# One block for setup and main work, gathers from the index table itself, edges three iterations behind nodes, and edge attributes copied in 50 pieces

**Profile.** How to read it: one execution, slowest core, us unless ns; L and a number is a source line. 1 busy time by engine, 2 the same in 40 slices (tenths; PEclk the granted TensorE clock), 3 DMA queues, 4 the chain that set the end, 5 groups by cost and what they waited for, 6 DMA issues and landing times.

```text
span 1501.1 us, 21349 instructions
## 1 busy us (share of the span) xinstructions
PE 1019.5 (68%) x5699; PEld 765.9 (51%) x5699; DVE 1102.9 (73%) x3789; ACT 780.3 (52%) x2168; POOL 1106.5 (74%) x992
## 2 busy tenths in 40 slices
PE   0778777777777745655564686775777766767774
PEld 0556665655555534655554454444544444445543
DVE  2989998999899997888889655565565655665562
ACT  0798998998889985666565232222222222222221
POOL 5777777777777605777777678887887878877885
PEclk9999998999999977676765698998898988898897
DMA  8477777787777744655554333333333333333332
GB/s 267 136 230 227 232 235 216 230 248 215 231 218 230 226 170 126 184 174 181 172 173 151 96 48 51 53 51 46 51 52 51 52 51 48 51 52 51 51 41 27
DMA packets 177732, 202.55 MB, mean 135 GB/s; under 512 B 22191, under 2 KB 130739, under 8 KB 177483
## 3 DMA queue, kind: packets, MB, share of 16 engines
q1 hardware_dynamic: 119305, 122.62, 25.5%
q0 software_dynamic: 56496, 71.62, 24.8%
q10 hardware_dynamic: 1810, 6.93, 1.5%
HBM read 90.62 MB, written 109.66 MB: 133 GB/s over the span
## 4 chain that ended last, share of the span: by engine, by line
POOL 39%; issue 23%; DMA 20%; DVE 11%; PE 4%; ACT 2%; POOLq 0%; DVEq 0%; ACTq 0%
POOL out_dram L1164 16%; POOL XE L1149 7%; DMA out_dram<-BD,sx 7%; POOL out_dram L1106 4%; DMA XE<-out_dram,ixs 3%; POOL XE L433 3%; POOL R L433 3%; POOL XN L433 3%; POOL O L433 3%; DVE st L543 2%; DMA XE<-in_x_dram,ix 2%; DMA XE<-in_x_dram 2%; DVE BD L578 1%; DMA out_dram<-BD 1%; DVE st L548 1%
## 5 line engine op out<-in xcount | busy, mean ns | idle before, releaser
L1106 POOL DMA_INDIRECT out_dram<-BD,sx x196 | 204.2, 1042 | 116.9 <-issue 60.8
L1278 DVE TENSOR_SCALAR XN<-bank,bwc 128x128 f32<-128x128 f32 x196 | 55.2, 345 | 254.9 <-PE bank L1418 254.9
L1149 POOL DMA_INDIRECT XE<-out_dram,ixs x196 | 196.5, 1003 | 61.8 <-issue 58.8
L704 ACT ACTIVATE BD<-BD,nmr,rstd 128x128 f32<-128x128 f32 x392 | 170.9, 489 | 48.5 <-DVE nmr L564 48.5
L1045 PE MATMUL bank<-BD 128*128 128x128 f32 x392 | 112.3, 383 | 118.6 <-DVE BD L923 118.6
L1164 POOL DMA_INDIRECT out_dram<-BS,sx x100 | 161.6, 1616 | 40.5 <-issue 32.4
L1164 POOL DMA_INDIRECT out_dram<-TS,sx x96 | 154.4, 1608 | 37.8 <-issue 27.9
L1397 PE MATMUL bank<-ident,XE 128*128 128x128 f32 x196 | 40.7, 343 | 177.2 <-DMA XE<-out_dram,ixs 177.2
L778 PE MATMUL bank<-wes,TS 128*128 128x132 f32 x392 | 100.7, 340 | 80.3 <-ACT TS L715 80.0
L1045 PEld LDWEIGHTS bank<-BD 128*128 128x128 f32 x392 | 88.5, 278 | 130.0 <-issue 130.0
L766 PE MATMUL bank<-ident,BD 128*128 128x128 f32 x588 | 105.4, 290 | 60.3 <-DVE BD L557 60.0
(11 more groups left out here) (238 smaller groups left out, 3197.3 us busy)
## 6 DMA issues: line engine op xcount, KB each, us to landing
out_dram<-BD SPq DMA_DIRECT2D x96, 512.0 KB, 3.1
base_rows<-BD SPq DMA_DIRECT2D x49, 256.0 KB, 4.2
BD<-base_rows SPq DMA_DIRECT2D x49, 256.0 KB, 3.4
H<-BD SPq DMA_DIRECT2D x49, 256.0 KB, 3.2
XE<-in_x_dram SPq DMA_DIRECT2D x13, 512.0 KB
BD<-bond_rows SPq DMA_DIRECT2D x49, 128.0 KB, 2.1
bond_rows<-in_edge_attr_dram ACTq DMA_DIRECT2D x1, 6250.0 KB, 24.3
XN<-in_x_dram SPq DMA_DIRECT2D x12, 512.0 KB, 6.1
```

Of the source, the lines that this page charges most:

```text
L704: last = nc.scalar.activation(OT[u][:, g, w:w + D], OT[u][:, g, w + D:w + 2 * D], ACT.Relu, bias=nmr[:, slot, t:t + 1], scale=rstd[:, slot ...
L1106: pool.indirect_dma_start(out, bass.IndirectOffsetOnAxis(sx[:, u, c:c + 1], 0), RO4[u][:, c, :], None, bounds_check=lim, oob_is_err=False) ...
L1149: pool.indirect_dma_start(XS4[u][:, c, :], None, halves, bass.IndirectOffsetOnAxis(ixs[:, u, c:c + 1], 0), bounds_check=None, oob_is_err=F ...
```

**Old kernel.**

| what | us |
|---|---|
| median of three runs | 1502.82 |
| the profiled execution itself | 1502.9 |
| its span in the profile | 1501.1 |
| first statistics of the rows stage (L543) start | 36.8 |
| last gather of the rows stage starts | 519.4 |
| last group taken by DVE (L578) ends | 544.1 |
| first and last scatter of the sums stage (L1106) start | 576.5 and 840.3 |
| first fetch (L1149) and last add (L1164) of the messages stage start | 845.1 and 1493.8 |

**Reference program.**

```python
h = relu(layernorm(x))
# layer 0: attention over the edges that end in a node, plus a linear map of every node
hs = (h @ W_embed).reshape(n, 4, 32)
z = dot_src[src] + dot_dst[dst]              # logits, one per edge and head
prob = exp(leaky(z) - m[dst]) / denom[dst]
x = x + (segment_sum(hs[src] * prob, dst) + h @ W_lin + bias)
# layer 1: a small network on every edge, summed at its row
h = relu(layernorm(x))
messages = relu(concat([h[row], h[col], bond]) @ W1 + b1) @ W2 + b2
messages = messages * sigmoid(bond @ Wa + ba)
x = x + (h + segment_sum(messages, row))
```

**Patch.** All of setup moves into the one block (`setup_*`, called ahead of `rows_*` on each engine); the sorting path stays, for unsorted edges, and the first gathers are made again there. What else is new in setup: the node loads of iterations 0 to 3 follow the index loads on SP; `gidx` is written ahead of the order check, and POOL issues the eight gathers of the first edge iteration as soon as it is written; the biases are loaded first on ACT's queue and split between the check's steps.

In the rows stage an iteration `it` now holds the nodes of iteration `it` and the edges of iteration `it - 3` (`AHEAD`), so it runs 52 times (`STOP`): 0 to 2 with nodes alone, 3 to 48 with both, 49 to 51 with edges alone. The copies into `ix4`, `sx` (in the sums stage) and `ixs`, with their waits, are gone: the indirect DMAs take their indices from `gidx` and `sidx`. The attribute copy becomes 50 pieces of 500 edges, one after the node load of each iteration on SP's queue. The masks and scatter indices are computed in iteration 0, the logit weights in iteration 1. The last nodes' stores are cut into partitions 22 to 31 and 32 to 127.

```diff
+        AHEAD = 3
+        STOP = ITS + AHEAD
+        def edge_gathers(pool, it, landed):
+            for c in range(G4):
+                if it >= AHEAD + 4:
+                    pool.wait_ge(out_taken, G4 * (it - 4) + c + 1)
+                for s in range(2):
+                    pool.indirect_dma_start(XA[it % 4][:, c, SRC - s, :], None, x,
+                                            bass.IndirectOffsetOnAxis(gidx[:, edge(it, c), s:s + 1], 0),
+                                            bounds_check=None, oob_is_err=False).then_inc(landed[c], 16)
...
+        def setup_sync(sp):
...
+            for it in range(4):
+                load_nodes(sp, it)
...
+            flag = sp.value_load(unsorted[0:1, 0:1], min_val=0, max_val=1)
+            with sp.If(flag > 0):
...
-                act.wait_ge(order_known, 1)
-                act.dma_start(bonds[0:E, :].rearrange("e c -> (e c)").rearrange("(a m) -> a m", a=P),
-                              bond.rearrange("e c -> (e c)").rearrange("(a m) -> a m", a=P)).then_inc(bond_rows, 16)
...
+            pool.wait_ge(ix_known, 1)
+            edge_gathers(pool, AHEAD, [ld_xe[AHEAD % 4][c] for c in range(G4)])
+            pool.wait_ge(order_known, 1)
+            with pool.If(pool.value_load(unsorted[0:1, 0:1]) > 0):
...
         def rows_gpsimd(pool):
-                    if c == 0:
-                        if released:
-                            pool.wait_ge(ix_ready, it - 3)
-                    if released:
-                        pool.wait_ge(out_taken, G4 * (it - 4) + c + 1)
-                    pool.sem_inc(go, 1)
...
+            for it in range(AHEAD + 1, STOP):
+                edge_gathers(pool, it, ld_xe[it % 4])
...
+                p0 = (NODES_PER_IT * ITS - N) // ROWS if it == ITS - 1 else 0
+                for lo, hi in ((p0, 32), (32, P)) if p0 else ((0, P),):
+                    sp.dma_start(rows[lo:hi, 2 * half:2 * half + 2, :], OT[u][lo:hi, 2 * half:2 * half + 2, 0:4 * D]
+                                 ).then_inc(st_o[u][half], 16)
...
+                if nodes(it + 4):
+                    load_nodes(sp, it + 4)
+                if it < PIECES:
+                    n = E // PIECES
+                    sp.dma_start(bonds2[bass.ds(flag * (P * COLS) + it * n, n), :].rearrange("e c -> (e c)").rearrange("(a m) -> a m", a=P),
+                                 bond[it * n:(it + 1) * n, :].rearrange("e c -> (e c)").rearrange("(a m) -> a m", a=P)
+                                 ).then_inc(bond_rows, 16)
...
         def rows_scalar(act):
-                nc.scalar.copy(ix4[:, u, :, :], gidx[:, bass.ds(it * G4, G4), :]).then_inc(ix_ready, 1)
...
+                    lo, hi = 0 if nodes(it) else 2 * D, 4 * D if edges(it) else 2 * D
+                    nc.scalar.activation(TS[:, g % 2, lo:hi], psT[g % 2][:, lo:hi], ACT.Relu).then_inc(ts_ready, 1)
+                    if g == 0 and edges(it - 1):
+                        take_h(it - 1, G4 - 1)
+                    if g and edges(it):
+                        take_h(it, g - 1)
+                    if g < 2 and nodes(it):
+                        scale_nodes(it, g + 2)
+                    if g >= 2 and nodes(it + 1):
+                        scale_nodes(it + 1, g - 2)
+                    if g == 0 and it + 1 < STOP:
                         act.wait_ge(norm_ready, it + 2)
...
         def sums_gpsimd(pool):
-                pool.wait_ge(sc_ix, it + 1)
                 pool.wait_ge(sc_rows, it + 1)
-                pool.sem_inc(sc_go, 1)
                 for c in range(G4):
-                    pool.indirect_dma_start(out, bass.IndirectOffsetOnAxis(sx[:, u, c:c + 1], 0), RO4[u][:, c, :], None,
+                    pool.indirect_dma_start(out, bass.IndirectOffsetOnAxis(sidx[:, it * G4 + c:it * G4 + c + 1], 0), RO4[u][:, c, :], None,
...
         def messages_gpsimd(pool):
-                pool.indirect_dma_start(XS4[u][:, c, :], None, halves, bass.IndirectOffsetOnAxis(ixs[:, u, c:c + 1], 0),
+                pool.indirect_dma_start(XS4[u][:, c, :], None, halves, bass.IndirectOffsetOnAxis(gidx[:, j, 0:1], 0),
```

More of the change, by code:

```diff
@@ L491, in rows_sync @@
                 load_base(sp, n, n)
-            for it in (ITS - 2, ITS - 1):
-                for half in range(2):
-                    store(it, it % 4, half)
         def rows_vector(dve):
@@ L651, in rows_vector @@
+            for n in range(2):
+                measure(n, 0, 8).then_inc(var_ready, 1)
+            scales(0)
+            measure(2, 0, 2)
+            for it in range(STOP):
+                body(it)
+            take(STOP - 1, G4 - 1)
             dve.wait_ge(h_taken, G4 * ITS)
@@ L782, in product @@
-                nc.tensor.matmul(b[:, 2 * D:3 * D + HEADS], t[:, DST * D:(DST + 1) * D], wls[:, :],
-                                 start=False, stop=True, skip_group_check=True).then_inc(mm_done, 1)
-            def body(it, u, k):
+                if edges(it):
+                    nc.tensor.matmul(a[:, 0:D + HEADS], t[:, SRC * D:(SRC + 1) * D], wes[:, :], start=True, stop=True, skip_group_check=True)
+                if nodes(it):
+                    for r in range(2):
+                        last = nc.tensor.matmul(b[:, r * D:(r + 1) * D], t[:, r * D:(r + 1) * D], wls[:, 0:D],
+                                                start=False, stop=r == 1 and not edges(it), skip_group_check=True)
```

804 lines of the change are left out of this document (384 added, 420 removed).

**Outcome.** The edit saved 1.3% of the run time.

The changed kernel took 1481.9 us (median of 4 runs, 1479.11 to 1485.42) against 1503.56 us for the kernel before (4 runs). The ratio is 0.9865, with a 95% interval of 0.9839 to 0.9892: 21.7 us faster, where 23.0 were forecast. The profile of after is of an execution of 1485.4 us, the slowest of the four, so its landmarks differ from those of before by 17.4 us of span and not by 21.7.

The account below looks back on a forecast made before the run. POOL's indirect DMAs were taken to pace every stage; start 4.6, tail 8.1, softmax 3.8 and last stores 6.5 us sum to 23.0 us off 1502.9, giving 1479.8 us, with a range of 1467 to 1490.

Parts of the forecast that it names:

- What bounds the kernel: Whole kernel: POOL's indirect DMAs pace rows, sums and messages; nothing else counts unless it moves POOL.
- Start, 4.6 us: Start of rows: POOL's first gather comes 7.0 us earlier, less 1.5 and 0.9 us, a gain of 4.6 us.
- The flag and the branch, 1.5 us: POOL between the first eight gathers and the next: loading the flag and branching costs 1.5 us.
- The 0.9 us for a slower cadence of the first gathers: First 32 gathers: with DVE working from the start they take 1.295 us and not 1.265, 0.9 us lost.
- so it is reached at about 40: First group of iteration 3, which gather 33 needs at 50 us: reached at about 40 us, so no wait.
- Steady rows, 0: Iterations 3 to 48 of rows: same work as now, attribute pieces cost nothing, gathers stay at 1.295 us; gain 0.
- Tail, 8.1 us: Last gather to last take: 16.6 us in place of 24.7, with 1.1 us a group for iteration 51; gain 8.1 us.
- The short tail's rival: Tail of rows: hand-offs pace groups with edges alone at about 2.1 us, so no tail gain, 1488 us; chance 0.17.
- Softmax 3.8 and last stores 6.5: Seam after the last take: earlier node work and additions save 3.8 us, no wait for stores to `out` saves 6.5.
- Sums and messages, 0: Sums and messages stages: POOL paces both with the same instructions, so a gain of 0.
- The DMA engines: Rival in rows: attribute pieces make the DMA engines the bound, 49 us more at 3.3 us a piece, 1529; chance 0.04.
- A better cadence by direct indices: Rival in rows: without the index path all 391 steps are 0.03 us shorter, 1467 us; chance 0.10 (shared with a longer tail gain).

Follow-up runs that it names:

- h: The kernel before, with indirect DMAs reading gidx and sidx and the index copies, their waits and sem_incs taken out: 1500.9 us, ratio 0.9989.
- c: The changed kernel with the 50 attribute pieces issued in the sums stage and not in rows: 1483.39 us, ratio 0.9857 to the kernel before.
- e: The changed kernel with the first eight gathers behind the order check and POOL's branch: 1486.45 us, ratio 0.9893 to the kernel before.
- a_again: The changed kernel once more, unaltered (also written a): 1485.95 us, ratio 0.9862 to the kernel before.
- g: The kernel before, with only the last iteration's stores cut at partition 32: 1496.04 us, ratio 0.9962.
- b: The changed kernel with the attribute copy as one DMA on ACT's queue after the order check: 1505.3 us, ratio 1.0004 to the kernel before.
- d: The changed kernel with two more transposes and two more matmuls per group in iterations with edges alone: 1483.98 us, ratio 0.9877 to the kernel before.
- i: The changed kernel with SP loading node rows 0 and 1, then the bias rows, then the rest: 1482.74 us, ratio 0.9855 to the kernel before.
- f: The changed kernel with DVE's rows-stage additions replaced by a one-operand multiplication by 1.0: 1475.59 us, ratio 0.9805 to the kernel before.
- k: The changed kernel with the centering as four 128x128 instructions taking the mean as a scalar: 1474.6 us, ratio 0.979 to the kernel before.
- l: The changed kernel with both the bias-rows-earlier SP setup and the centering as four scalar-operand instructions: 1471.8 us, ratio 0.9795 to the kernel before.
- j: The changed kernel with each rows-stage addition of 128x512 as two of 128x256: 1490.57 us, ratio 0.9898 to the kernel before.

**Why the prediction was right, and where its steps were not.**

The time was 2.1 us above the forecast and within the range. The steps:

- **What bounds the kernel: right.** Every change of the time is a change of POOL's own path. The index copies (h) and the pieces' place (c) are off it and count for nothing.
- **Start, 4.6 us: near, by terms that were not.** The first gather came 7.5 us earlier, not 7.0. The flag and the branch, 1.5 us, cost nothing: their size was right (e), but I put them on the path, where POOL still had gathers to run. The 0.9 us for a slower cadence of the first gathers didn't come either: without the wait they took 1.267 us each (1.264 before), since the first of the additions that hold gathers comes only at 44.7 us. What came in place of both is the wait at gather 33. The failed step is the estimate "so it is reached at about 40": it was 48.4. DVE began at 16.2 and not at about 12, and the three node iterations took 32 us from there and not 28. That cost 1.6 us (2.5 in a_again), so that gather 33 was 5.75 us earlier than before.
- **Steady rows, 0: wrong.** The failed step is "Iterations 3 to 48 do what an iteration does now". The work is the same, but it lies differently in time: the step rose from 1.295 to 1.308 us, 4.8 us over 359 steps. Of these 4.0 are the longer gathers: 1.8 with additions, 1.4 with the centering (1.2 of it in one gather, number 391) and the rest with other instructions. It is more than scatter, though its size isn't certain: before, g and h have steps of 1.292 to 1.298, and the seven profiles with the changed rows stage left as it is (after, a, b, c, d, e, i) 1.301 to 1.315. That the additions and the centering are what makes gathers long is shown, since f and k each take the share of one away. Whether the second operand or the length does it is not separated: both edits change both. That direct indices and pieces are not the cause is shown too (h, c). Why the new order has more of these instructions running when a gather starts is only argued: DVE goes on when a gather's rows have landed, so its work keeps its distance to the gathers, and the order of that work changed.
- **Tail, 8.1 us: mis-sized, 5.5.** The term is 1.1 us a group for groups with edges alone. It is 1.0 at the full clock (l) and 1.74 at 0.50, where the profiles of after and of a_again were. I read the clock of before in that stretch (0.99) and didn't ask what it would be with fewer matmuls. The short tail's rival (2.1 us a group) was nearer in what it said than in its number.
- **Softmax 3.8 and last stores 6.5: right.** The seam fell by 10.4 us against 10.3, and g shows 6.4 for the stores alone. That the cut suffices is shown; whether the earlier issue alone would have done is not.
- **Sums and messages, 0: right.** 0.5 more and 1.1 less.
- **The rivals.** The DMA engines did not become the bound: share 0.79, and c shows no cost of the pieces. A better cadence by direct indices was refuted (h).

In the profiled executions: 7.5 at the start, less 1.6 at gather 33, less 4.8 in the steps, 5.5 in the tail, 10.4 in the seam, 0.6 in the two last stages make 17.6 of the 17.4 us of span. In the medians of all runs it is 21.7. The forecast of 23.0 is nearer to the median than its steps were to the profile, which is in part luck: terms of 4.8 and 1.6 us were missing and the tail was 2.6 too large, while the start, ahead of that wait, was forecast 2.8 too small.

**What to carry to other kernels.**

Where one engine's instruction stream sets the pace, look not only at how many instructions it issues but at how much longer they are than their median, and at what runs on the neighbour when they start: half a percent of this kernel's time could be had back by turning one DVE instruction with two tensors into four short ones with a scalar operand. A transfer that is hidden today is hidden by a certain cover; if a change shortens that cover, as the early start and the three node iterations ahead of it do here, the transfer has to be moved or cut in the same change. A stretch with less work for TensorE may run at half the clock, so hand-offs taken from a busy stretch are too cheap for it.

**What the hardware showed that I had not expected.**

- Gathers are held by a DVE addition or centering that is running when they start, until it ends (their extra time is what it still runs, less 0.12 to 0.14 us), and not by an addition that starts later in the gather (the centering still did when it began 0.14 us into one, in f). In after the statistics (L532, L537) and the products from PSUM (L570) that were running at a gather's start did not hold it: 105 and 80 of them with 0.32 and 0.39 us left on average, and less than 0.001 us of extra time. The Trainium skill, SBUF — State Buffer, section SBUF: two separate sides, calls the shared port pair an exclusive lock that is kept for a whole instruction. The trace agrees in that a gather is held until the addition ends, and adds two things: an addition that begins more than 0.06 us into a gather costs neither engine anything (491 of them, 0.003 us each for the gather; none of the additions and centerings in after takes over 0.70 us), and a second instruction close behind can follow ahead of the waiting gather (j).
- With one operand it can be the other way round: in k ten of the centering's instructions that begin about 0.6 us after a gather's start take 0.38 to 0.42 us, where the usual is 0.28.
- A flag load and a branch on POOL cost 1.7 us with the first gather's start where they stand alone, and nothing behind gathers already issued.
- TensorE stood 21 us for six bias rows of at most 1 KB, issued at 13.0 to 17.4 us while a copy of 6250 KB from another queue, issued at 10.5, was in flight (b).
- TensorE's clock was granted at 0.50 in a stretch in which it was busy for all 4.00 us, after 4 us in which it was busy for 1.70, and at 1.00 in the next 4 us with the same kind of work (l).
